# Crossed-attention scores as three row-tiled fp32r products, with the low parts of queries and keys made by VectorE

### Which function is being tuned?

```python
kv = context @ Wkv
k, v = jnp.split(kv, 2, axis=-1)
q = x @ Wq
q, k, v = (_split_heads(q), _split_heads(k), _split_heads(v))
dots = jnp.einsum('bhnd,bhmd->bhnm', q, k) * SCALE
dots = dots - (1.0 - mask.astype(jnp.float32))[:, None, :, None] * MASK_NEG
attn = jax.nn.softmax(dots, axis=-1)
```

### What was edited?

Crossed queries and keys are written by ScalarE rounded to fp32r (high parts), and VectorE then reads the same bank again, subtracts the high part and writes a low part. A group's bank, and the scores that read the group, now wait for the low part. Crossed scores are low x high, high x low and high x high, each still one product per half of the rows. Self-attention scores are as before.

```diff
+        q_hi, k_hi = (sb(name, [P, 2, NC, T], F32R) for name in ("q_hi", "k_hi"))
+        q_lo, k_lo = (sb(name, [P, 2, NC, T], F32R) for name in ("q_lo", "k_lo"))
...
-            return q_copied.sem, q_copied.at(b, off, g - NG + 1)
+            return q_lo_ready.sem, q_lo_ready.at(b, off, g - NG + 1)
...
-            return {"V": (v_ready, g + 1), "Q": (q_copied, g - NG + 1), "K": (k_copied, g - NG + 1),
+            return {"V": (v_ready, g + 1), "Q": (q_lo_ready, g - NG + 1), "K": (k_lo_ready, g - NG + 1),
...
-                for t in range(NT):
-                    for i, own in enumerate(OWN):
-                        last = nc.tensor.matmul(score_ps[(s + i) % 2][:, halves[t]], q_sb[own, g % 2, c, tiles[t]],
-                                                k_sb[own, g % 2, c, :], start=t == 0, stop=True,
-                                                skip_group_check=True)
-                        if t == NT - 1:
-                            last.then_inc(scored.sem, 1)
+                products = ((q_sb, k_sb),) if g < NG else pieces(
+                    (q_hi, k_hi), (q_lo, k_lo))
+                for t in range(NT):
+                    for n, (q, k) in enumerate(products):
+                        for i, own in enumerate(OWN):
+                            last = nc.tensor.matmul(score_ps[(s + i) % 2][:, halves[t]], q[own, g % 2, c, tiles[t]],
+                                                    k[own, g % 2, c, :], start=t == 0 and n == 0,
+                                                    stop=n == len(products) - 1, skip_group_check=True)
+                            if t == NT - 1 and n == len(products) - 1:
+                                last.then_inc(scored.sem, 1)
...
-            def crossed_copy(b, ps, kind, g, off):
+            def crossed_high(b, ps, kind, g, off):
 
                 act.wait_ge(scored.sem, scored.at(b, off, HG * (g - 2) + HG))
                 if kind == "Q":
-                    nc.scalar.activation(flat(q_sb[:, g % 2, :, :]), ps, ACT.Copy,
-                                         scale=-SCALE).then_inc(q_copied.sem, 1)
+                    nc.scalar.activation(flat(q_hi[:, g % 2, :, :]), ps, ACT.Copy,
+                                         scale=-SCALE).then_inc(q_hi_ready.sem, 1)
...
+            def crossed_low(b, ps, kind, g, off):
+
+                if kind == "Q":
+                    dve.wait_ge(q_hi_ready.sem, q_hi_ready.at(b, off, g - NG + 1))
+                    nc.vector.scalar_tensor_tensor(flat(q_lo[:, g % 2, :, :]), ps, -SCALE,
+                                                   flat(q_hi[:, g % 2, :, :]).bitcast(F32), ALU.mult,
+                                                   ALU.subtract).then_inc(q_lo_ready.sem, 1)
+                else:
+                    dve.wait_ge(k_hi_ready.sem, k_hi_ready.at(b, off, g - NG + 1))
+                    nc.vector.tensor_tensor(flat(k_lo[:, g % 2, :, :]), ps, flat(k_hi[:, g % 2, :, :]).bitcast(F32),
+                                            ALU.subtract).then_inc(k_lo_ready.sem, 1)
...
+                elif kind in ("Q", "K"):
+                    crossed_low(b, ps, kind, g, off)
```

More of the change, by code:

```diff
@@ L221, in layer @@
         gatesT, bout_sb = swap[0:HD, 0, 0:T], swap[:, 1, 0:D]
-        q_sb, k_sb = (sb(name, [P, 2, NC, T]) for name in ("q_sb", "k_sb"))
+        with nc.sbuf_tensor("q_sb", [P, 2, NC, T], F32) as q_sb, nc.sbuf_tensor("k_sb", [P, 2, NC, T], F32) as k_sb:
+            pass
+        q_hi, k_hi = (sb(name, [P, 2, NC, T], F32R) for name in ("q_hi", "k_hi"))
+        q_lo, k_lo = (sb(name, [P, 2, NC, T], F32R) for name in ("q_lo", "k_lo"))
         v_sb = sb("v_sb", [P, 2, NT, GW])
@@ L305, in layer @@
         pT_ready = Signal("pT_ready", NH)
-        q_copied = Signal("q_copied", NG)
-        k_copied = Signal("k_copied", NG)
+        q_hi_ready = Signal("q_hi_ready", NG)
+        k_hi_ready = Signal("k_hi_ready", NG)
         ctx_hi_ready = Signal("ctx_hi_ready", 1)
@@ L316, in layer @@
         max_ready = Signal("max_ready", NH)
+        q_lo_ready = Signal("q_lo_ready", NG)
+        k_lo_ready = Signal("k_lo_ready", NG)
         cos_done = Signal("cos_done", 2 * NG, first=-2)
@@ L326, in key_ready @@
                 return roped.sem, roped.at(b, off, order_of("K", g) + 1)
-            return k_copied.sem, k_copied.at(b, off, g - NG + 1)
+            return k_lo_ready.sem, k_lo_ready.at(b, off, g - NG + 1)
         def query_ready(b, off, g):
@@ L899, in unit @@
                     act.wait_ge(q_projected.sem, q_projected.at(b, off, g + 1))
-                    crossed_copy(b, ps, kind, g, off)
+                    crossed_high(b, ps, kind, g, off)
                 elif kind == "K" and g >= NG:
                     act.wait_ge(k_projected.sem, k_projected.at(b, off, g + 1))
-                    crossed_copy(b, ps, kind, g, off)
+                    crossed_high(b, ps, kind, g, off)
                 elif kind in ("L1", "L2"):
@@ L918, in unit @@
                     last.then_inc(gate_exp.sem, 1)
-            def crossed_copy(b, ps, kind, g, off):
+            def crossed_high(b, ps, kind, g, off):
                 act.wait_ge(scored.sem, scored.at(b, off, HG * (g - 2) + HG))
                 if kind == "Q":
-                    nc.scalar.activation(flat(q_sb[:, g % 2, :, :]), ps, ACT.Copy,
-                                         scale=-SCALE).then_inc(q_copied.sem, 1)
-                else:
-                    nc.scalar.activation(flat(k_sb[:, g % 2, :, :]), ps, ACT.Copy).then_inc(k_copied.sem, 1)
+                    nc.scalar.activation(flat(q_hi[:, g % 2, :, :]), ps, ACT.Copy,
+                                         scale=-SCALE).then_inc(q_hi_ready.sem, 1)
+                else:
+                    nc.scalar.activation(flat(k_hi[:, g % 2, :, :]), ps,
+                                         ACT.Copy).then_inc(k_hi_ready.sem, 1)
             def opening():
```

### What does the profiler show before the change?

One profiled execution on the slowest core, in us unless ns is written; L12 is line 12 of the kernel. 1 busy time (PEld: TensorE's weight loads), 2 busy tenths in 40 slices (PEclk: granted clock), 3 DMA queues, 4 the chain that ended last, 5 costly groups with the idle time before them and its releaser, 6 DMA issues.

```text
span 517.0 us, 9831 instructions; the slowest of 8 cores (514.1 to 517.0 us)
## 1 busy us (share of the span) xinstructions
PE 464.6 (90%) x3422; PEld 376.6 (73%) x3422; DVE 301.4 (58%) x961; ACT 278.8 (54%) x812; POOL 193.8 (37%) x189
## 2 busy tenths in 40 slices
PE   4649787789999899999999899999999999999777
PEld 4637555678778678888788778788787877887565
DVE  3767644465778464554767464564768364543347
ACT  3226776388564664276555663376565562476610
POOL 1136433154565532053465441143555441134300
PEclk9759989899999999999999999999999999999999
DMA  7941413000000000010000000010000000000000
GB/s 181 281 130 42 122 41 93 1 22 22 1 2 2 1 1 11 6 42 22 1 1 2 1 1 11 15 33 22 0 2 2 12 1 0 27 1 1 1 7 20
DMA packets 13328, 15.32 MB, mean 30 GB/s; under 512 B 2016, under 2 KB 10208, under 8 KB 13280
## 3 DMA queue, kind: packets, MB, share of 16 engines
q1 hardware_dynamic: 12864, 14.69, 10.2%
q10 hardware_dynamic: 416, 0.01, 0.0%
HBM read 13.65 MB, written 1.05 MB: 28 GB/s over the span
## 4 chain that ended last, share of the span: by engine, by line
PE 67%; DVE 9%; issue 8%; ACT 7%; POOL 4%; POOLq 0%; ACTq 0%; DVEq 0%
PE unit_ps L620 14%; PE score_ps L778 11%; PE oT_ps L812 10%; PE pT_ps L794 9%; PE unit_ps L608 7%; PE wo_ps L838 7%; PE unit_ps L630 5%; ACT probs L962 3%; POOL probs L1388 2%; ACT pT L950 1%; POOL k_sb L1370 1%; DVE probs L1113 1%; DVE swap L1130 1%; PE pT_ps L630 1%; DVE oT_lo L1268 1%
## 5 line engine op out<-in xcount | busy, mean ns | idle before, releaser
L1388 POOL TENSOR_TENSOR probs<-probs,inv_sum 128x512 f32<-128x512 f32 x128 | 132.9, 1040 | 215.4 <-DVE inv_sum L1096 215.4
L962 ACT ACTIVATE probs<-score_ps,neg_max 128x256 f32<-128x256 f32 x128 | 59.6, 477 | 45.8 <-DVE neg_max L1103 45.8
L950 ACT ACTIVATE pT<-pT_ps 128x512 f32<-128x512 f32 x128 | 75.5, 593 | 15.8 <-PE pT_ps L794 15.7
L794 PE MATMUL pT_ps<-ident,probs 128*128 128x128 f32 x512 | 78.9, 281 | 4.3 <-POOL probs L1388 3.7
L962 ACT ACTIVATE probs<-probs,neg_max 128x256 f32<-128x256 f32 x128 | 63.6, 500 | 31.1 <-DVE probs L1113 31.1
L778 PE MATMUL score_ps<-k_sb,q_sb 64*128 64x256 f32 x512 | 73.4, 405 | 7.1 <-ACT probs L962 3.9
L794 PEld LDWEIGHTS pT_ps<-ident,probs 128*128 128x128 f32 x512 | 56.2, 141 | 31.3 <-issue 28.7
L812 PE MATMUL oT_ps<-pT,v_sb 128*64 128x256 f32 x512 | 70.3, 396 | 4.5 <-ACT pT L950 4.4
L1113 DVE TENSOR_SCALAR_CACHE_REDUCE probs<-score_ps,mask_add 128x256 f32<-128x256 f32 x128 | 54.2, 479 | 14.7 <-PE score_ps L778 14.3
L620 PE MATMUL unit_ps<-xs_hi,w_lo 128*128 128x256 f32 x176 | 53.9, 306 | 8.9 <-issue 8.9
L778 PEld LDWEIGHTS score_ps<-k_sb,q_sb 64*128 64x128 f32 x512 | 44.8, 186 | 20.1 <-issue 6.6
(11 more groups left out here) (190 smaller groups left out, 1022.7 us busy)
## 6 DMA issues: line engine op xcount, KB each, us to landing
landing<-dram_we SPq DMA_DIRECT2D x8, 256.0 KB, 3.0
landing<-dram_ckv SPq DMA_DIRECT2D x7, 256.0 KB, 12.5
landing<-dram_so SPq DMA_DIRECT2D x4, 256.0 KB, 10.7
landing<-dram_cq SPq DMA_DIRECT2D x4, 256.0 KB, 10.9
landing<-dram_co SPq DMA_DIRECT2D x4, 256.0 KB, 3.7
xn<-dram_ctx SPq DMA_DIRECT2D x4, 256.0 KB, 2.7
landing<-dram_sv SPq DMA_DIRECT2D x3, 256.0 KB, 8.7
x_in<-dram_x SPq DMA_DIRECT2D x3, 256.0 KB, 2.7
```

The lines of the kernel that those rows point to most:

```text
L794: last = nc.tensor.transpose(pT_ps[s % 2][:, k * T + t * P:k * T + (t + 1) * P], probs[:, hs % P_BUFS, t, k * P:(k + 1) * P], ident[:])
L950: nc.scalar.activation(flat(pT[:, s % 2, :, :]), pT_ps[s % 2][:], ACT.Copy).then_inc(pT_ready.sem, 1)
L962: last = nc.scalar.activation(dst, src, ACT.Exp, bias=neg_max[:, h % STATS, t:t + 1], scale=1.0 if h < H else -1.0, accum_out=row_sum[:, h ...
L1388: nc.gpsimd.tensor_tensor(weights, weights, inv.unsqueeze(2).to_broadcast([P, NT, T]), ALU.mult).then_inc(probs_ready.sem, 1)
```

### How fast was the old version?

| | us |
|---|---|
| time, median of 3 runs (519.73 to 520.19) | 519.73 |
| the profiled execution's own time | 518.99 |
| its span on the slowest core | 517.0 |
| TensorE matmuls busy | 464.6 (90%) |
| VectorE busy | 301.4 (58%) |
| ScalarE busy | 278.8 (54%) |
| GpSimd busy | 193.8 (37%) |
| float32 score matmuls busy (512 records, self and crossed) | 73.4 |
| the chain that ended last: TensorE | 67% |
| the chain that ended last: VectorE | 9% |

### What happened to the run time?

The edit hardly moved the run time (-0.4%).

The changed kernel takes 517.56 us (median of 7 runs, 516.63 to 518.32) against 519.73 us. The ratio is 0.996 with a 95% interval of 0.9947 to 0.9972: 2.1 us faster, between 1.5 and 2.8.

A forecast was written before the change was run, and what follows sets the result against it. The prediction took TensorE, busy 90% of the span, to bound the kernel where the change acts. Shorter bursts and new waits summed to 519.7 - 4.8 + 6.4 = 521.3 us, with a range of 513.5 to 535.

The forecast's parts named there:

- the waits for the low parts: TensorE, at banks released only after VectorE's low part: 0.2 us for each of 32 units, 6.4 us more.
- The burst: TensorE, two crossed heads' scores: twelve fp32r records with overlapping halves take 0.92 us against 1.06, put as 0.15 us less.
- How many bursts pay: TensorE, crossed heads: the shorter burst was counted for all 32 pairs on a core, 4.8 us less.
- The opposite guess: Banks are released before TensorE comes back, nothing waits, and the shorter bursts alone are left: 515 us.
- The rival of loads that don't overlap: TensorE weight loads for the two halves don't overlap: twelve records take 1.36 us, 0.5 us more a pair, about 536 us.

### Why was the prediction wrong?

The forecast was 521.3 us and slower; the kernel took 517.56 us and is faster. The measured time lies within the range of 513.5 to 535 us, but the direction was wrong: the price of the waits for the low parts was put three times too high.

**The main cause.** The scores of two crossed heads take TensorE 0.91 us in place of 1.06 us, because the twelve fp32r products run as six pairs, one product on each half of the rows, 0.12 us apart. With those bursts alone, and no low parts made, the stretches between score bursts came out 3.0 us shorter in all and the kernel was 2.1 us faster (ratio 0.9959, 0.994 to 0.9979); with both heads put on the same half the burst took 1.62 us and the kernel 536.7 us. VectorE's low parts took back 2.1 us of it by the same stretches, less than the bursts gave.

**The burst: right.** The prediction halved the distance of fp32r products on the whole array (0.12 us) and so put the burst at 0.92 us. Measured: 0.91 us. (0.92 us is 0.14 us less than 1.06, not the 0.15 that the prediction went on with; the 0.15 happens to be what was measured.)

**How many bursts pay: too large.** All 32 were counted, 4.8 us. The stretches between bursts show 3.0 us. The second burst of each sequence is followed by transposes that wait for the softmax of heads just begun, and from the second sequence on these start 1.27 us after the burst's start both before and after. The eighth gave almost nothing either: from its start to the next sequence's first burst it is 5.97 us with float32 bursts and 5.94 us with short ones. So in sequences 2 and 3 six bursts of eight paid, 0.95 us a sequence; in the last it was 0.77 us. In sequence 1 the eight bursts gave 0.29 us: TensorE's waits of over 0.15 us in that stretch grew from 2.9 to 4.0 us (core 6), and took back most of the gain.

**The waits for the low parts: the step that failed.** The prediction put 0.2 us on each of 32 units, 6.4 us, because a low part of a late unit (one that is read out of its bank a step after it is computed) stands on VectorE behind the row maxima of two heads, and TensorE would come back to the bank too early. With the low parts alone and float32 scores the kernel was 1.9 us slower (ratio 1.0036, 1.0025 to 1.0048), and the trace has TensorE waiting for them at five places: 0.72 us ahead of the first crossed scores, about 0.5 us at one value projection of sequence 1, and 0.3 us at each of three later expert products, 2.1 us together. At the other 27 units no wait for a low part shows. In sequences 2 and 3 the crossed heads take 45.93 us with the low parts as without. So this term was three times too large, and it alone turned the sum round: the prediction had 4.8 us of gain against 6.4 us of waits, and with 2.1 us in place of the 6.4 it would have come to 519.7 - 4.8 + 2.1 = 517.0 us. The runs have 3.0 against 2.1. The delay of a release was never compared with the start of the bank's next user; the timeline of the kernel before had both. A unit that starts at 337.11 us on core 0, for example, wants a bank whose late copy ended at 334.8 us, so 2.3 us of delay were free there. The changed kernel used almost all of it: on core 0 this unit's low part ended at 335.05 us, 2.15 us after ScalarE's write of the high part, and the next user of the bank began at 335.25 us without a wait for it. The release was late by much more than 0.2 us, as foreseen; what was missed is that TensorE came later still. The opposite guess, that nothing waits and 515 us are left, was nearer, but it left out the five waits and counted all 32 bursts too.

**The rival of loads that don't overlap: ruled out.** The prediction's worse case was that weight loads for the two halves follow one another, at the 0.11 us by which products of 8 and 16 columns are apart: 1.36 us for twelve records and 536 us for the kernel. But the trace shows two loads and two products in 0.12 us. This agrees with the Trainium skill, page "TensorEngine Tiling (Array Packing)", section "Key Properties", by which different tiles of the array can load weights and multiply in parallel. When both heads were put on one half, the kernel did end at 536.7 us, which is the price of losing the overlap of the halves.

**What stays open.** By the stretches, waits cost 2.1 us and short bursts gave 3.0 us. In the changed kernel, up to the last score burst, 1.1 us were left (0.9 by addition; beside the short bursts the wait at the value projection of sequence 1 cost 0.3 us in place of 0.5). But 2.1 us were measured (1.5 to 2.8). In the profiled executions the rest lies behind the last score burst, and goes with the granted clock of TensorE. That end took 35.6 us on two cores of before and 36.8 to 37.8 us on six (median of all 36.9), and 35.6 us on six cores of after and 36.6 us on two. These are the window from 490 to 495 us on a core of before with 37.8 us (core 4) and the same on core 6 of after; the columns are the window, the busy us of TensorE, weight loads, VectorE, ScalarE and GpSimd, the granted clock (as a share of full speed) and the DMA's share and rate:

```profile
490.00:495.00 5.00, 4.16 (x23) 4.16 (x24) 1.77 (x6) 0.07 (x1) 0.00 (x0) 0.66 0.01 3
```

```profile
490.00:495.00 5.00, 3.62 (x30) 3.52 (x30) 2.43 (x8) 0.60 (x1) 0.51 (x1) 1.00 0.01 3
```

In this window the clock was 0.66 to 0.72 on all six long cores of before (part of it at the lower of its two levels, 1.2 in place of 2.4 GHz) and 1.00 on its two short ones and on every core of after. The two cores of after with 36.6 us, core 6 among them, had a low clock later, 0.83 and 0.84 from 505 to 510 us. TensorE's busy time ahead of the fall does not explain it: from 485 to 490 us it was 3.19 us on core 4 of before and also on core 2, where the clock stayed at 1.00.

Why the clock fell on so many cores of before is not shown. The kernel with low parts and float32 scores had 35.6 us on seven cores as well, and was slower by what its waits cost, so the shorter end can't be put down to the bursts. Nor is it only a matter of which executions were profiled: over the cores and executions the mean span fell by 2.0 us with the change (516.0 to 514.0), rose by 1.5 us with the low parts alone and fell by 2.9 us with the short bursts alone. The first two of these are 0.9 and 0.6 us lower than the stretches say, and no run settles why. So the direction is accounted for, but about half of the 2.1 us is not.

### What carries over to other kernels?

A float32 product over half the rows can be had as three fp32r products for less TensorE time (0.91 us against 1.06 us for two heads), with both halves at work. With all of it on one half the fp32r products took 1.62 us; eight float32 records there would take about 1.9 us (an estimate: 8 x 0.21 us, their measured distance on one half, and the 0.2 us at a burst's end), but that was not run. Before a cost is put on work that another engine adds behind a buffer's release, look up when the buffer's next user starts in the trace of before: the delay is free up to there, and multiplying a mean wait by the number of uses is no estimate. And count only the bursts after which TensorE does not wait for something else.

### What did the runs show of the hardware?

The program's order of products within a burst did not matter. With three products for the upper half, then three for the lower, the trace still has them start in pairs, and the burst takes 0.91 us as with alternating products. Started strictly in that order, with 0.12 us between neighbours on one half, the last product would start three steps later, and the burst would take about 1.3 us (an estimate: 0.91 + 3 x 0.12). The Trainium skill, page "TensorE: Matmul & The Clock Gate", Part 3 ("Packing small matmuls — row/col tiling"), has products start strictly in program order and only weight loads pulled ahead; this run doesn't agree with that. The trace has the starts of the products, not the order in which they were handed to the engine.

Weight loads hide behind products on the same rows: twelve fp32r products of 256 columns on one half, each with its own load of 128 columns, follow at 0.12 us. Products of 8 and 16 columns with such a load each still follow at 0.11 us, so nearly the whole distance could be the load's, and the 256 columns come at almost no extra time. The Trainium skill, page "TensorE: Matmul & The Clock Gate", Part 3 ("Packing small matmuls — row/col tiling"), has one sentence by which a load overlaps with running products only on other rows; the trace does not agree with it. It is compatible with another sentence of that part, by which a load into the background weight buffer is pulled ahead of running products too. With the same page's figure of columns / 1.2 ns (section "LDWEIGHTS (loading the stationary operand)") a load that did not overlap would add an estimated 107 ns to each product, and the measured distance of 0.12 us leaves no room for that.
